# Softmax normalisation of an attention kernel: row sums moved by DMA, one reciprocal, and a broadcast in two bfloat16 halves

**Profile.** The page is one execution under the profiler, slowest core; times in us unless marked ns, Lnnn a source line. Parts: engine busy times, 40 slices in busy tenths (PEclk is TensorE's granted clock), DMA queues, the critical chain, the costliest instruction groups (busy, mean ns, idle before and its releaser), DMA issues.

```text
span 3813.4 us, 33594 instructions; the slowest of 8 cores (3785.9 to 3813.4 us)
## 1 busy us (share of the span) xinstructions
PE 2724.0 (71%) x10856; PEld 972.2 (25%) x10856; DVE 1395.9 (37%) x1873; ACT 1384.0 (36%) x1432; POOL 64.9 (2%) x122
## 2 busy tenths in 40 slices
PE   2443878668777478889737767887687863698897
PEld 0110222112222123333303322222122221243343
DVE  5654444445453120220263344545354533102100
ACT  0111878568760112122000106776287810211210
POOL 0000000000000000000000000000000000000000
PEclk7655989889988689999857878899798986899998
DMA  3000000000001833143001110000100006422432
GB/s 100 0 1 6 3 4 3 3 2 4 3 3 24 135 57 67 34 77 67 1 5 24 23 23 2 4 3 4 23 4 3 4 16 111 91 45 45 89 56 100
DMA packets 28708, 120.72 MB, mean 32 GB/s; under 512 B 3456, under 2 KB 7552, under 8 KB 18304
## 3 DMA queue, kind: packets, MB, share of 16 engines
q0 software_dynamic: 20832, 97.53, 14.9%
q1 hardware_dynamic: 7712, 21.05, 1.7%
HBM read 203.50 MB, written 8.39 MB: 56 GB/s over the span
## 4 chain that ended last, share of the span: by engine, by line
PE 52%; DVE 18%; ACT 12%; DMA 7%; issue 6%; another core or an unknown queue 2%; DVEq 1%; ACTq 0%; SPq 0%; POOLq 0%; POOL 0%
ACT POOL L359 10%; DVE POOL L138 6%; DMA POOL<-w_h 6%; PE PS_A L538 5%; PE PS_B L538 4%; PE PS_A L508 4%; PE PS_A L301 4%; PE PS_B L508 4%; DVE SCR L138 3%; PE PS_D L538 3%; DVE PF L138 3%; PE PS_C L373 3%; PE PS_D L373 3%; DVE sstat L138 2%
## 5 line engine op out<-in xcount | busy, mean ns | idle before, releaser
L359 ACT ACTIVATE POOL<-PS_A,ebias 128x1024 bf16<-128x1024 f32 x512 | 569.7, 1113 | 432.8 <-PE PS_A L306 316.4
L359 ACT ACTIVATE POOL<-PS_B,ebias 128x1024 bf16<-128x1024 f32 x512 | 567.9, 1109 | 68.4 <-PE PS_C L377 34.1
L138 DVE RECIPROCAL PF<-SCR 1x512 f32<-1x512 f32 x128 | 428.0, 3344 | 13.2
L508 PE MATMUL PS_A<-BIG,POOL 128*128 128x512 bf16 x1024 | 258.4, 398 | 158.4 <-DMA POOL<-w_h 155.6
L301 PE MATMUL PS_A<-BIG,POOL 64*128 64x512 bf16 x512 | 199.0, 389 | 130.5 <-ACT POOL L359 127.2
L142 ACT ACT_TABLE_LOAD x16 | 20.5, 1283 | 687.9 <-PE PS_A L508 510.7
L508 PE MATMUL PS_B<-BIG,POOL 128*128 128x512 bf16 x1024 | 249.3, 388 | 0.0
L138 DVE CAST POOL<-X 128x512 bf16<-128x512 f32 x128 | 55.2, 431 | 497.4 <-PE PS_C L198 468.1
L301 PE MATMUL PS_B<-BIG,POOL 64*128 64x512 bf16 x512 | 199.5, 390 | 34.3 <-ACT POOL L359 17.6
L373 PE MATMUL PS_C<-POOL 128*65 128x512 bf16 x512 | 215.6, 421 | 0.0
L373 PE MATMUL PS_D<-POOL 128*65 128x512 bf16 x512 | 208.3, 407 | 6.9 <-ACT POOL L359 6.9
(11 more groups left out here) (118 smaller groups left out, 3139.6 us busy)
## 6 DMA issues: line engine op xcount, KB each, us to landing
POOL<-w_h POOLq DMA_DIRECT2D x64, 1024.0 KB, 8.8
POOL<-w_h POOLq DMA_DIRECT2D x2, 8192.0 KB, 56.3
X<-xT SPq DMA_DIRECT2D x8, 1024.0 KB, 23.1
yT<-X SPq DMA_DIRECT2D x8, 1024.0 KB, 11.3
BIG<-POOL SPq DMA_DIRECT2D x64, 64.0 KB, 1.9
POOL<-wqkv_kv POOLq DMA_DIRECT2D x16, 256.0 KB, 4.4
POOL<-wqkv_q POOLq DMA_DIRECT2D x16, 256.0 KB, 3.6
POOL<-fco_h POOLq DMA_DIRECT2D x8, 256.0 KB, 4.2
```

Of the source, the lines that this page charges most:

```text
L138: return p.inc(getattr(nc.vector, name)(*a, **k), "dve", 1)
L359: nc.scalar.activation(psb, PSx[:, :], AF.Exp, bias=ebias[:, c:c + 1], scale=0.125),
L508: tt = nc.tensor.matmul(PSx[:, ucoff:ucoff + 512], wg[:, dc * 512 + j * 128: dc * 512 + j * 128 + 128], BIG2[:, hoff(dc):hoff(dc) + 512], ...
```

**Timings so far.**

- time, median of 2 runs: 3907.53 us (3869.88 to 3945.18)
- the profiled execution: time, span of its slowest core: 3814.41 us, 3813.4 us
- mean granted TensorE clock, share of full speed: 0.850 to 0.855 over the cores
- TensorE matmul, VectorE, ScalarE busy: 2724.0 us (71%), 1395.9 us (37%), 1384.0 us (36%)
- exponentials (L359), 1024 of them: 1137.6 us, 1.11 us each
- reciprocals, 128 of them: 428.0 us, 3.34 us each

**Reference program.**

```python
scores = jnp.einsum('bihd,bjhd->bhij', q, k) / scale
attn = jax.nn.softmax(scores, axis=-1)
out = jnp.einsum('bhij,bjhd->bihd', attn, v)
...
x = x + attn_a(layernorm(x));  x = x + ffn(layernorm(x))
x = x + attn_b(layernorm(x));  x = x + ffn(layernorm(x))
```

**Change tried.** The two sum rows are copied first, to partition 0 of one tile, and two DMA transfers bring them to partitions 0 and 32 of another. One reciprocal over 33 partitions handles both. The result is split into a bfloat16 value and a bfloat16 remainder, and the broadcast of a head is two bfloat16 matmuls over 512 columns that accumulate, in place of two float32 matmuls over 256 columns each. The wait for all earlier transfers moves behind the copies out of PSUM.

```diff
--- before.py
+++ after.py
@@ -162,6 +162,7 @@
         vop("memset", ones_b[:, :], 1.0)
         vop("memset", ones_f[:, :], 1.0)
         vop("memset", epsb[:, :], EPS)
+        vop("memset", SCR[0:64, 0:512], 1.0)
         vop("memset", POOL[:, P_VAR:P_VAR + 16896], 1.0)
 
         p.inc(nc.sync.dma_start(identb[:, :], identb_d), "s16", 16)
@@ -310,14 +311,17 @@
                 if pending[0] is None:
                     return
                 rc_, raw0_, bncap_, ocols_, cp_ = pending[0]
-                bank = obank(cp_, 0 if i < 2 else 1)
-                R = RECIP0 if i < 2 else RECIP1
-                hoffq = (i % 2) * 256
+                h = i // 2
+                bank = obank(cp_, h)
+                row = 0 if h == 0 else 32
+                hilo = SCR[row:row + 1, 512:1024].bitcast(BF16)
+                rhs = hilo[:, 0:512] if i % 2 == 0 else hilo[:, 512:1024]
                 if i == 0:
                     p.wait(nc.tensor, "dve", rc_)
-                p.inc(nc.tensor.matmul(bank[:, hoffq:hoffq + 256], ones_f[64:65, :],
-                                       R[:, hoffq:hoffq + 256],
-                                       start=True, stop=True), "te", 1)
+                p.inc(nc.tensor.matmul(bank[0:64, 0:512],
+                                       ones_b[row:row + 1, 0:64], rhs,
+                                       start=(i % 2 == 0), stop=(i % 2 == 1)),
+                      "te", 1)
 
             def flush_pending():
                 if pending[0] is None:
@@ -400,13 +404,23 @@
                 cp = c % 2
                 raw0 = POOL[0:64, raw_off + cp * 512:raw_off + cp * 512 + 512]
                 bncap = POOL[0:64, bnc_off + cp * 512:bnc_off + cp * 512 + 512]
-                p.wait(nc.vector, "s16")
+                vop("tensor_copy", PF[0:1, 0:512], obank(cp, 0)[64:65, 0:512])
+                hsums = vop("tensor_copy", PF[0:1, 512:1024],
+                            obank(cp, 1)[64:65, 0:512])
+                p.wait(nc.sync, "dve", hsums)
+                p.inc(nc.sync.dma_start(SCR[0:1, 0:512], PF[0:1, 0:512]),
+                      "s16", 16)
+                p.inc(nc.sync.dma_start(SCR[32:33, 0:512], PF[0:1, 512:1024]),
+                      "s16", 16)
                 vop("tensor_copy", raw0, obank(cp, 0)[0:64, 0:512])
                 vop("tensor_copy", bncap, obank(cp, 1)[0:64, 0:512])
-                vop("tensor_copy", SCR[64:65, 0:512], obank(cp, 0)[64:65, 0:512])
-                vop("tensor_copy", SCR[64:65, 512:1024], obank(cp, 1)[64:65, 0:512])
-                vop("reciprocal", RECIP0, SCR[64:65, 0:512])
-                rc = vop("reciprocal", RECIP1, SCR[64:65, 512:1024])
+                p.wait(nc.vector, "s16")
+                vop("reciprocal", PF[0:33, 0:512], SCR[0:33, 0:512])
+                hl = SCR[0:33, 512:1024].bitcast(BF16)
+                vop("tensor_copy", hl[:, 0:512], PF[0:33, 0:512])
+                vop("tensor_copy", PF[0:33, 512:1024], hl[:, 0:512])
+                rc = vop("tensor_sub", hl[:, 512:1024], PF[0:33, 0:512],
+                         PF[0:33, 512:1024])
                 pending[0] = (rc, raw0, bncap, c * T + qq * QW, cp)
             for i in range(4):
                 flush_part(i)
```

**After the run.** Change in run time: -3.1%.

The changed kernel took 3704.26 us in the median of 11 runs (3687.84 to 3833.01), the kernel before 3851.25 us in the median of 10 runs (3802.17 to 3950.03). In some executions the cores of a die show a lower granted clock; every ratio in this document leaves those runs out. The ratio here is 0.9688, with a 95% interval of 0.9648 to 0.9728: 3.1% faster, about 119 us of the 3814.41 us of the profiled execution before, and less than the two medians suggest. The profiled execution took 3689.61 us.

A forecast was written before the change was run, and what follows sets the result against it. ScalarE's exponentials and TensorE's products, releasing each other in turn, were taken to set the pace, with block ends exposed. Savings of 71 us in loops and 26 us at ends, together 97, gave 3810 us from 3907.5; range 3760 to 3870.

The forecast's parts named there:

- I expect 3810 us from 3907.5: Whole kernel: forecast time after the change and its starting time; range 3760 to 3870, faster by over 2% at 0.70.
- 97 us: Whole kernel: total predicted saving, 71 us inside the loops plus 26 us at the exposed ends.
- Only 0.2 us per pair would survive, 71 us saved: Broadcast inside the next pair's loop: of 1.47 us lost per pair 0.2 stays, 56 x 1.27 = 71 us saved.
- The exposed ends, 26 us: Eight query-block ends: shorter chain and broadcast save some 3.3 us each, 26 us together.
- about 9.3 us: Exposed block ends: copies, transfer, one reciprocal and three short VectorE operations take this in place of 10.88 us.
- the three short operations: VectorE chain at the exposed block ends: three short operations, at most 0.79 us each.
- The four matmuls: Broadcast at block ends: four overlapping bfloat16 matmuls, at most 0.60 us each, about 2 us in place of 3.68.
- Transfers of 6 us would make the kernel slower: Row transfers of 6 us, not 1.9: chain late in 56 pairs and eight ends, about 4010 us; slower by over 2%: 0.06.
- little: Inside the loop: chain ends about 9 us after the last product, first broadcast comes about 10 us after it.

**Why the prediction was right in its mechanism and wrong in its time.**

**The main cause.** Inside a pair, the exponentials and TensorE's products release each other every 1.15 us. The old broadcast held TensorE for 0.62 us in each of four such steps (499.67 to 500.29 in the trace before), and the step took 1.50 us (499.67 to 501.17):

```profile
499.67 0.69 PE L318 MATMUL PS_C<-PF,ones_f 1*128 1x256 f32 x2
...
500.29 0.39 PE L301 MATMUL PS_A<-BIG,POOL 64*128 64x512 bf16 x1
...
501.17 0.69 PE L318 MATMUL PS_C<-PF,ones_f 1*128 1x256 f32 x2
```

The new one holds it for 0.33 us and the step takes 1.20 us: the hold shrank by 0.29 us and the step by 0.30, and 0.33 us nearly fits into the idle time that TensorE has in a step. Four steps went from 6.07 to 4.80 us, and over 56 pairs 78.6 of the 116.3 us that the mean core gained came from them. With only the broadcast changed to bfloat16, on the old chain and without the remainder, these steps fell by 71.9 us and the kernel ran at 0.9784 of the time before; with the float32 broadcast put back into the changed kernel, a pair took 19.8 us again instead of 18.6. So the main cause inside the loop is the broadcast's length on TensorE. The reciprocals being ready earlier are the smaller part: with the float32 broadcast they took 17.0 us off these steps, and beside the short broadcast at most the 6.7 us that are left of the 78.6.

From start to start, the float32 matmul costs 0.62 us / 256 = 2.42 ns by column, the bfloat16 one 0.33 us / 512 = 0.64 ns: a factor of 3.8. The Trainium skill, "FP8 and Floating Point Precision", section "TensorE Precision Notes", says that true float32 takes four passes through the array; the measured 3.8 agrees.

**The step that failed: "I expect 3810 us from 3907.5".** The prediction took 97 us off a median of two runs that lay 75 us apart (3869.88 and 3945.18), though the profiled execution, from which every price in the sum was read, took 3814.41 us. Ten runs then gave 3851.25 us, and the lowest was 3802.17. From the profiled execution the same sum gives 3814.4 - 97 = 3717 us, against 3689.6 in the profile after and 3704.26 in the median, inside a range as wide as the one stated. The range of 3760 to 3870 missed by its starting point first. The sum itself was 19 us short of the 116.3 us that the mean core gained: 7.6 us inside the pairs and about 6 us at the block ends, both below, and about 5 us that are not assigned.

**Only 0.2 us per pair would survive, 71 us saved.** The prediction let 0.2 us survive of the 1.47 us that the broadcast cost in a pair. The size per group was exact: 6.07 to 4.80 us is 1.27. That the 0.2 came out to the digit is luck in part, since no row stood behind it. The sum was 7.6 us short, because one group of before was taken for all. Over the 56 groups the mean before was 351.7 / 56 = 6.28 us. Most groups took about 6.07, but a few were long, since the reciprocals sometimes came after TensorE was ready for them: on the profiled core two groups took 10.20 and 11.41 us, after waits of 0.61 and 1.24 us, and the granted clock was 0.50 behind both. The second of them:

```profile
2438.24 0.66 PE L318 MATMUL PS_D<-PF,ones_f 1*128 1x256 f32 x2 [1.24 <-DVE PF L138]
```

```profile
2440.00:2450.00 10.00, 10.00 (x25) 2.77 (x24) 1.31 (x2) 4.45 (x4) 0.00 (x0) 0.50 0.00 0
```

With one reciprocal and the float32 broadcast kept, no group waited and all took about 5.98 us.

**The exposed ends, 26 us.** At the eight ends of query blocks nothing covers the chain from the last product to the broadcast. It was priced at about 9.3 us and TensorE waited 9.44. Two errors inside that price nearly cancelled, which is luck: from the second row copy to the reciprocal the transfers took 2.4 us and not 1.9 (538.31 to 540.67), and the three short operations 1.7 us and not 2.4 (544.12 to 545.84). Of the 1.44 us by which the wait shrank, about 0.6 belong to a part of the change that the prediction did not price, the wait for earlier transfers that moved behind the copies. Before, VectorE stood idle for the store of the previous pair, and its first copy started 0.78 us after the last product (546.95 to 547.73); in the changed kernel it starts 0.17 us after it (536.56 to 536.73). No run moves that wait alone.

```profile
546.57 0.38 PE L377 MATMUL PS_E<-POOL 128*65 128x512 bf16 x1
...
547.73 0.68 DVE L138 CAST POOL<-PS_D 64x512 bf16<-64x512 f32 x1 [2.10 <-DMA BIG<-POOL]
```

The four matmuls were priced at about 2 us and took 1.00, so a gap shrank by 4.04 us instead of 3.3, about 32 us over eight ends. The mis-sized term is the broadcast there. The change puts the two heads' rows on partitions 0 and 32, and their matmuls run at the same time; from partition 64 alone, four bfloat16 matmuls of the same size took 1.82 us; the granted clock was 0.50 each time. The Trainium skill, "TensorEngine Tiling (Array Packing)", section "Tiling Modes", says that the array can be split into tiles that are tied to partitions and work independently; the trace agrees, with starts at 545.99 and 546.00 us.

**Transfers of 6 us would make the kernel slower.** This was the prediction's strongest case against itself. The transfers took 1.6 us (median) to land, at most 3.7. The new chain ended at 416.19 us (415.51 + 0.68) and its first matmul started at 417.03: 0.84 us were left over, "little" as predicted.

```profile
415.51 0.68 DVE L138 TENSOR_TENSOR SCR<-PF 33x512 bf16<-33x512 f32 x1
```

Where a transfer was late, the loss was real. The timeline of VectorE and TensorE in one such pair of the changed kernel, and then the busy time of the stretches before the wait and after it (window, length, busy us and instructions of PE, PEld, DVE, ACT, POOL, granted clock, DMA share, GB/s); its 16 key tiles took 23.6 us instead of 18.6:

```profile
2348.13 3.35 DVE L138 RECIPROCAL PF<-SCR 33x512 f32<-33x512 f32 x1 [2.96 <-DMA SCR<-PF]
...
2353.45 0.37 PE L321 MATMUL PS_D<-SCR,ones_b 1*64 1x512 bf16 x1 [1.11 <-DVE SCR L138]
```

```profile
2340.00:2353.00 13.00, 10.28 (x44) 2.81 (x43) 7.48 (x9) 12.47 (x12) 0.00 (x0) 1.00 0.03 7
2356.00:2364.00 8.00, 8.00 (x22) 1.61 (x20) 1.36 (x2) 4.63 (x5) 0.00 (x0) 0.50 0.00 0
```

That is the rarer outcome. Over the eight cores 24 pairs waited 0.51 to 1.11 us for the chain. In two of them, with waits of 1.01 and 1.11 us, the granted clock fell to 0.50 and the pair took 23.4 and 23.6 us; in the other 22, among them waits of 1.02, 1.06 and 1.09 us, it stayed at 1.00 and the pair took 19.2 to 19.7 us. One of these, on core 1:

```profile
655.20 0.37 PE L321 MATMUL PS_C<-SCR,ones_b 1*64 1x512 bf16 x1 [1.09 <-DVE SCR L138]
```

```profile
656.00:664.00 8.00, 7.17 (x31) 1.94 (x29) 1.74 (x3) 7.11 (x7) 0.00 (x0) 1.00 0.03 8
```

**What the transfers and the single reciprocal are for.** The prediction counted them as a small gain at the block ends. They also make room for the split. A reciprocal takes 3.34 us for one partition and 3.35 us for 33, so handling both heads at once saves one of them; the split adds three operations, from 414.47 to 416.19 us, 1.7 us together. With the split on the old chain instead, TensorE waited about 2.15 us in a pair, the granted clock was at 0.50 behind most of these waits, a pair took 24.4 us, and the kernel was 5.8% slower than before. Neither the gain nor the loss of that kernel can be read from its matmuls alone: they are the same in number and size as in the changed kernel.

**What to carry to other kernels.**

In this loop, where two engines release each other, a small matmul cost what it overhung their slack, not its share of busy time: read the pace with it and without it from the timeline, and shorten it until it fits. Before lengthening the chain that feeds such a matmul, measure how early that chain ends; where it ends just in time, first take something out of it, as one reciprocal for both heads did here. And start a predicted time from the execution whose rows carry the sum, not from a median of two runs 2% apart.

**What the runs showed of the hardware that was not expected.**

Matmuls with one contracted row each, at partitions 0 and 32 and into different banks, ran side by side without any further instruction: 1.00 against 1.82 us in bfloat16, 2.01 against 3.68 us in float32, all at a granted clock of 0.50.

A wait of 1.11 us inside an otherwise busy loop was followed by a fall of the granted clock from 1.00 to 0.50, that is from 2.4 to 1.2 GHz, and the pair lost 5.0 us (23.6 against 18.6) to a wait of 1.1 us. With 2.59 us of wait the clock after it was 0.53. But waits of 1.02, 1.06 and 1.09 us at the same place left the clock at 1.00 and cost about their own length (pairs of 19.7 us), while one of 0.61 us in the kernel before was followed by 0.50. So the length of one wait did not decide it here, and what did is open; where the clock fell, a short stall cost several times its length.

The time of a transfer within the chip's SBUF hardly depended on its size: 1.6 us for 2 KB, 1.9 us for 64 KB (medians, from issue to landing). The Trainium skill, "DMA: Bandwidth & Descriptors", section "Rules for kernel authors", says that transfers under 64 KB are mostly overhead; these two numbers agree.
